# Two edits to a two-layer graph network kernel: paced gathers in layer 0, and messages moved from ScalarE to VectorE in layer 1

## The chip, the cores and the metric

The kernel runs on one core of one Trainium2 chip. The metric is the device time of the whole program in microseconds. Five engines work side by side and are ordered by semaphores alone: TensorE (PE), VectorE (DVE), ScalarE (ACT), GpSimd (POOL) and SyncE (SP). An instruction that waits for a semaphore holds up everything behind it on its own engine.

## What is computed

A graph of 12,500 nodes with 64 features each and 412,500 edges goes through two layers. Layer 0 takes a mean over each node's neighbours. Layer 1 weighs every edge with a small network and a sigmoid gate, and takes the sum and the maximum of the gated rows.

```python
h = relu(layernorm(x))
# layer 0: mean over neighbours
summed = segment_sum(h[src], dst); deg = segment_sum(1, dst)
x = x + relu(h @ W_self + summed / max(deg, 1) @ W_neigh + b)
h = relu(layernorm(x))
# layer 1: gated messages
xs = h[src]
e = sigmoid(relu(concat([xs, h[dst]]) @ We1 + be1) @ We2 + be2)
m = e * xs                                   # the message of an edge
m_sum, m_max = segment_sum(m, dst), segment_max(m, dst)
h2 = relu(concat([m_max, m_sum, h]) @ Wn1 + bn1)
x = x + h2 @ Wn2 + bn2 + h
```

## The kernel before, in words

Nodes are sorted by degree and cut into 98 tiles of 128; a tile's node lies on a partition. The edges of a node lie in *slots* (columns).

**Layer 0** counts, for a tile, how often each source node occurs, as a product of one-hot rows: VectorE writes the one-hot rows (`hot_rows`, eight calls for a pair of tiles, two instructions each, each counting up `s_hot`), TensorE multiplies them, ScalarE evicts the counts, TensorE multiplies these with the features. Beside this, POOL fetches rows of the finished part of layer 1's table `hA_table` for up to 12 slots a node ahead of time (`early_gather`: 24 indirect gathers a group, in the order of six pieces of four, into `extra_f`), from indices that VectorE has staged (`estage`), and SP stores each piece to `early_rows` in DRAM. In each half of a group POOL also scatters a finished tile's own rows (`own_rows_of`), for which it waits for ScalarE. The group for pair q-1 is staged by VectorE just before pair q. A last part of the early gathers (`early_rest`) comes after layer 0 with nothing beside it.

**Layer 1** goes through the tiles one after the other, those with most slots first. A tile's slots are worked in *chunks* of four: three early chunks, which ScalarE loads for the next tile with one DMA from `early_rows` (`load_early`, L1690), and then late chunks, whose rows POOL gathers one slot at a time (`gather_layer`) into a ring of 32 slots. SP passes on that four slots have landed (L894); ScalarE tells POOL that slots are free (`l1.used`). The order of one chunk w is written out by hand:

- VectorE: `pre_act` (L1441) adds the source's and the target's part; `maximum` (L1464) and `add` (L1473) take the messages of chunk w-2 into the running maximum and sum; `weigh` (L1447) and `score` (L1453) make the edge's score `z`. The order is pre, maximum, weigh, add, score.
- ScalarE: `messages_of` makes the sigmoid `gate` of chunk w (L1718) when `z` is there, and then the messages, four instructions of 128x64, one a slot (L1723).

A tile has its three early chunks, two late ones, a counted one, and the rest in a loop. In the second chunk's wake VectorE closes the tile before (`tile_end`); ScalarE and TensorE take its two products and its output from there, in between the gates, and only after the output's copy does ScalarE issue the next tile's early load. The output is scattered by POOL at the end.

Of the kernel before, what the change touches and what calls it, by code (L numbers as in the profile page):

```python
# [34 lines left out]
P = 128  # L35
# [31 lines left out]
SUBS = 4  # L67
SUB_PAIRS = PAIRS // SUBS
BANK_PAIRS = 4
PAIR_GROUPS = PAIRS // BANK_PAIRS  # L70
# [36 lines left out]
def gnn_kernel(nc, x, src, dst, w_self, w_neigh, b0, we1, be1, we2, be2, wn1, bn1, wn2, bn2, out):  # L107
# [61 lines left out]
    with ExitStack() as ctx:  # L169
# [390 lines left out]
        def _(pool):  # L560
# [83 lines left out]

            def early_gather(jj, c, ready):
# [13 lines left out]
                own_rows_of(jj * 2 + c, 1)  # L659
# [20 lines left out]
            for s in range(EPIECES):  # L680
# [10 lines left out]
            early_gather(TPAIRS // 2, 0, READY[-1])  # L691
            for g in range(GROUPS_L0, GROUPS_E):
# [214 lines left out]
        def _(v):  # L907
# [542 lines left out]
            def score(w):  # L1450
# [31 lines left out]

            def chunk(w, rows, i, older=True, first=False, counted=None):
# [19 lines left out]
            def tile(i, before_it, next_it):  # L1503
# [4 lines left out]
                earlier = before_it is not None  # L1508
                chunk(before, early_rows_of(i, 0), i, older=earlier)
                chunk(v.snap(before + 1), early_rows_of(i, 1), i, older=earlier)  # L1510
                if earlier:
                    tile_end(before_it, before)
                    wait_alone(v, s_ends, i * 2)
                for e in range(2, ECHUNKS):
                    chunk(v.snap(before + e), early_rows_of(i, e), i, first=e == 2)
                v.wait_ge(l1.landed, slots_before + SLOTS)
                chunk(v.snap(before + ECHUNKS), late_rows(slots_before), i, first=ECHUNKS == 2)
                slot_1 = v.snap(slots_before + first_late(slots), min_val=1, max_val=MAXCOLS)
                v.wait_ge(l1.landed, slot_1 + SLOTS)
                chunk(v.snap(before + (ECHUNKS + 1)), late_rows(slot_1), i)  # L1520
                slot_2 = v.snap(slot_1 + SLOTS, min_val=1, max_val=MAXCOLS)
                v.wait_ge(l1.landed, slot_2 + SLOTS)
                chunk(v.snap(before + (ECHUNKS + 2)), late_rows(slot_2), i,
                      counted=v.snap(first_late(slots), min_val=1, max_val=SLOTS))
                walk.go_on(slots, slots_before, n, before, next_it)
                with v.If(n > ECHUNKS + 3):
                    with v.Fori(ECHUNKS + 3, n) as c:
                        w = v.snap(before + c)
                        slot = v.snap(slot_1 + c * SLOTS - (ECHUNKS + 1) * SLOTS)
                        v.wait_ge(l1.landed, slot + SLOTS)  # L1530
                        chunk(w, late_rows(slot), i)

            v.sem_inc(s_acc, 3)
            v.sem_inc(s_cmax, 3)
# [16 lines left out]
            tile(T - 1, T - 2, None)  # L1551
            chunks = v.snap(walk.before, min_val=2, max_val=MAXCHUNKS)
            for k in range(2):
                maximum(v.snap(chunks + k), False)
# [10 lines left out]
        def _(act):  # L1565
# [148 lines left out]

            def messages_of(w, rows):

                act.wait_ge(s_z, w + 1)
                act.activation(gate[:, bass.ds(w & 1, 1), :], z[:, bass.ds(w & 1, 1), :], ACT.Sigmoid,  # L1718
                               bias=be2_col[:, 0:1]).then_inc(s_gate, 1)
                act.wait_ge(s_acc, w + 2)  # L1720
                act.wait_ge(s_gate, w + 1)
                for s in range(SLOTS):
                    last = act.activation(  # L1723
                        msg[:, bass.ds(w & 1, 1), s, :].rearrange("p a d -> p (a d)"), rows[:, s, 0:D], ACT.Copy,
                        scale=gate[:, bass.ds(w & 1, 1), s:s + 1].rearrange("p a s -> p (a s)"))
                last.then_inc(s_msg, 1)

# [23 lines left out]
            def tile(i, before_it, own_next, early_next, next_it):  # L1751
# [3 lines left out]
                if before_it is not None:  # L1755
                    h_copy(before_it)
                messages_of(act.snap(before + 1), early_rows_of(i, 1))
                if before_it is not None:
                    act.sem_inc(l1.used, SLOTS)
                messages_of(act.snap(before + 2), early_rows_of(i, 2) if ECHUNKS > 2 else late_rows(slots_before))  # L1760
                if before_it is not None:
# [4 lines left out]
                for e in range(3, ECHUNKS):  # L1766
                    messages_of(act.snap(before + e), early_rows_of(i, e))
                if ECHUNKS > 2:
                    messages_of(act.snap(before + ECHUNKS), late_rows(slots_before))
                if before_it is not None:  # L1770
# [3 lines left out]
                with act.Fori(0, first_late(slots)):  # L1774
                    act.sem_inc(l1.used, 1)
                messages_of(act.snap(before + (ECHUNKS + 1)), late_rows(slot_1))
                if before_it is not None:
# [9 lines left out]
                act.sem_inc(l1.used, SLOTS)  # L1787
                messages_of(act.snap(before + (ECHUNKS + 2)), late_rows(act.snap(slot_1 + SLOTS)))
                walk.go_on(slots, slots_before, n, before, next_it)
                with act.If(n > ECHUNKS + 3):  # L1790
                    with act.Fori(ECHUNKS + 3, n) as c:
                        w = act.snap(before + c)
                        done(w - 1)
                        act.sem_inc(l1.used, SLOTS)
                        messages_of(w, late_rows(act.snap(slot_1 + c * SLOTS - (ECHUNKS + 1) * SLOTS)))
                if next_it is not None:
                    messages_of(act.snap(before + n), early_rows_of(next_it, 0))
                    done(before + n)
# [4 lines left out]
            walk = Walk(act, "walk_act")  # L1803
            act.sem_inc(s_msg, 2)
            messages_of(0, early_rows_of(0, 0))
            tile(0, None, False, False, 1)
# [171 lines left out]
```

## Time and profile before

| what | value |
|---|---|
| time, median of 3 runs | 5430.75 us (5428.1 to 5432.65) |
| profiled execution, its own time | 5428.92 us |
| its span, first to last instruction | 5427.2 us |
| DVE busy | 4034.8 us (74%) |
| POOL busy | 3692.4 us (68%) |
| ACT busy | 2775.1 us (51%) |
| PE busy | 2010.1 us (37%) |
| ACT, message instructions L1723 (x3448) | 921.6 us |
| first late gather of layer 1 | 2448.4 us |
| last tile's end, then the output scatter | 5288 us |

A busy share of the whole span says little here, since layer 0 and layer 1 have different limits and the tiles of layer 1 get shorter as it goes on. The trace is therefore read by stretches that begin and end with tiles. A row of the timeline has the start, the duration and, in brackets, the engine's idle time before the instruction and what ended it; DVE instructions overlap a little at their ends, so what one adds is the distance of starts.

### The profile page before, as it was taken

What the parts mean: (1) busy time and instruction counts of PE and PEld (TensorE: products, weight loads), DVE (VectorE), ACT (ScalarE), POOL (GpSimd) and SP (SyncE); (2) the same over time, 40 slices, a digit from 0 to 9 for tenths busy, and PEclk for the clock granted to TensorE, in tenths of its full rate; (3) what the DMA queues carried; (4) which work ended last, traced back from release to release, by engine and by line L of the source; (5) the groups of instructions that cost most, each with busy time, mean ns of one, the idle gap of its engine ahead of it and who ended that gap; (6) DMA issues with size and microseconds to landing.
All of it is one profiled execution on the core that took longest, in us unless ns stands there. A gap on an engine that the chain in (4) does not pass through costs nothing.

```text
span 5427.2 us, 104517 instructions
## 1 busy us (share of the span) xinstructions
PE 2010.1 (37%) x18241; PEld 1773.2 (33%) x18241; DVE 4034.8 (74%) x8508; ACT 2775.1 (51%) x7285; POOL 3692.4 (68%) x3830
## 2 busy tenths in 40 slices
PE   0005899999999998000111111111111111111120
PEld 0004888888888888000000000111111111111110
DVE  6788788888888886006777778878888888887770
ACT  7304777888888886003444444444445445554440
POOL 5545217777777777767777777777777777766647
PEclk9999999999999999555555555555555555555555
DMA  6610315455554455453434444444444444443440
GB/s 211 166 24 27 42 53 174 161 161 158 163 160 160 158 163 167 157 156 100 125 113 123 125 123 123 125 132 124 135 133 133 135 138 140 143 129 126 124 99 24
DMA packets 491280, 696.11 MB, mean 128 GB/s; under 512 B 249885, under 2 KB 339843, under 8 KB 491163
## 3 DMA queue, kind: packets, MB, share of 16 engines
q0 software_dynamic: 181472, 381.28, 25.1%
q1 hardware_dynamic: 228085, 172.05, 10.3%
q10 hardware_dynamic: 81638, 141.95, 7.7%
q14 instruction: 69, 0.57, 0.0%
q8 instruction: 16, 0.26, 0.0%
HBM read 513.68 MB, written 163.18 MB: 125 GB/s over the span
## 4 chain that ended last, share of the span: by engine, by line
POOL 23%; PE 21%; issue 20%; DVE 15%; DMA 8%; ACT 6%; ACTq 4%; DVEq 2%; POOLq 0%; SPq 0%
POOL counts_f L579 17%; PE ps_acc L1864 10%; PE ps L1856 9%; DMA counts_f<-early_rows 5%; POOL extra_f L579 4%; ACT counts_f L1624 3%; DVE act_w L1447 3%; DMA counts_f<-hA_table,stage 2%; DVE pre L1441 2%; DVE run_max L1464 1%; ACT msg L1723 1%; DVE z L1453 1%; POOL out_dram L724 1%; DVE pre L1056 1%; ACTq L1723 1%
## 5 line engine op out<-in xcount | busy, mean ns | idle before, releaser
L579 POOL DMA_INDIRECT counts_f<-hA_table,stage x2144 | 2074.1, 967 | 786.1 <-issue 630.8
L1624 ACT ACTIVATE counts_f<-ps 128x784 bf16<-128x784 f32 x1568 | 1270.6, 823 | 465.0 <-PE ps L1856 383.2
L1441 DVE TENSOR_TENSOR pre<-counts_f,ps 128x512 f32 (+1 forms) x862 | 587.6, 682 | 821.2 <-SPq L894 320.3
L579 POOL DMA_INDIRECT extra_f<-hA_table,estage x984 | 933.3, 948 | 314.9 <-issue 309.6
L1723 ACT ACTIVATE msg<-counts_f,gate (+1 forms) x3448 | 921.6, 337 | 315.9 <-ACT gate L1718 293.8
L1864 PE MATMUL ps_acc<-pieces_f,counts_f 128*128 128x192 bf16 x9604 | 1018.0, 246 | 3.2 <-issue 3.2
L1864 PEld LDWEIGHTS ps_acc<-pieces_f,counts_f 128*128 128x128 bf16 x9604 | 883.0, 138 | 4.1 <-issue 3.8
L1856 PE MATMUL ps<-hot 128*128 128x196 bf16 x6272 | 819.3, 252 | 126.9 <-ACT counts_f L1624 107.4
L1935 PE MATMUL ps_acc<-ident,h_tile 128*64 128x128 f32 x98 | 38.5, 393 | 2203.9 <-DVE cat L1500 2203.9
L1718 ACT ACTIVATE gate<-z,be_col (+1 forms) x862 | 256.2, 297 | 1159.9 <-DVE z L1453 821.4
L1935 PEld LDWEIGHTS ps_acc<-ident,h_tile 128*64 128x64 f32 x98 | 12.5, 128 | 2220.0 <-issue 2220.0
L1283 DVE TENSOR_TENSOR hot<-ps_t,iota_hi 128x3136 bf16<-128x3136 bf16 x392 | 697.7, 1780 | 0.0
L1856 PEld LDWEIGHTS ps<-hot 128*128 128x128 bf16 x6272 | 534.0, 98 | 218.0 <-issue 190.3
L1447 DVE SCALAR_TENSOR_TENSOR act_w<-pre,ps 128x512 f32<-128x512 f32 x862 | 584.9, 679 | 0.1
L1453 DVE TENSOR_REDUCE z<-act_w 128x512 f32 x862 | 583.0, 676 | 0.5 <-DVE act_w L1447 0.5
L1283 DVE TENSOR_TENSOR hot<-ps_t,iota_lo 128x2048 bf16<-128x2048 bf16 x392 | 479.0, 1222 | 103.5 <-PE ps_t L1846 69.9
L1464 DVE TENSOR_TENSOR run_max<-run_max,msg 128x256 f32<-128x256 f32 x764 | 320.6, 420 | 5.8 <-ACT msg L1723 5.8
L637 POOL DMA_INDIRECT own_rows<-node x98 | 97.4, 994 | 276.9 <-ACT node L1635 232.4
L1473 DVE TENSOR_TENSOR run_sum<-run_sum,msg 128x256 f32<-128x256 f32 x666 | 277.9, 417 | 0.0
L579 POOL DMA_INDIRECT extra_f<-hA_table,pieces_of x192 | 181.7, 946 | 58.5 <-issue 58.5
L1940 PE MATMUL ps<-catT,w_n1a 128*128 128x128 f32 x196 | 75.1, 487 | 386.4 <-ACT hT L1745 341.5
L1940 PEld LDWEIGHTS ps<-catT,w_n1a 128*128 128x128 f32 x196 | 49.1, 311 | 422.7 <-issue 422.7
(231 smaller groups left out, 2851.2 us busy)
## 6 DMA issues: line engine op xcount, KB each, us to landing
early_rows<-extra_f SPq DMA_DIRECT2D x294, 384.0 KB, 3.0
counts_f<-early_rows ACTq DMA_DIRECT2D x98, 1152.0 KB
counts_f<-hA_table,stage POOLq DMA_INDIRECT x2144
counts_f<-counts_f SPq DMA_DIRECT2D x67, 288.0 KB, 2.6
extra_f<-hA_table,estage POOLq DMA_INDIRECT x984
own<-own_rows ACTq DMA_DIRECT2D x98, 130.0 KB
hA_table<-node ACTq DMA_DIRECT2D x98, 96.0 KB
ranked_rows<-zeros SPq DMA_DIRECT2D x1, 3724.0 KB, 48.2
```

What stands on the lines that cost most here:

```text
L579: return pool.indirect_dma_start(to, None, table, bass.IndirectOffsetOnAxis(ap=idx, axis=axis))
L1283: v.tensor_tensor(hot[:, s & 1, :, :, :], ids.unsqueeze(2).to_broadcast(shape), iota.unsqueeze(1).to_broadcast(shape), ALU.is_equal).then_ ...
L1441: v.tensor_tensor(pre[:, :, :], rows[:, :, D:WROW], ps_b[:, bass.ds(i & 1, 1), :].to_broadcast([P, SLOTS, H]), ALU.add).then_inc(s_pre, 1)
L1447: v.scalar_tensor_tensor(out=act_w[:, :, :], in0=pre[:, :, :], scalar=0.0, in1=bc_mid(ps_we2, SLOTS), op0=ALU.max, op1=ALU.mult).then_inc( ...
L1453: v.tensor_reduce(of_two(z, w).rearrange("p a s -> p (a s)"), act_w[:, :, :], AX.X, ALU.add).then_inc(s_z, 1)
L1464: v.tensor_tensor(run_max[:, :, :], run_max[:, :, :], messages(w), ALU.max).then_inc(s_cmax, 1)
L1473: v.tensor_tensor(run_sum[:, :, :], run_sum[:, :, :], messages(w), ALU.add).then_inc(s_acc, 1)
L1624: act.activation(counts[:, c, nodes, :].rearrange("p (b h) t -> p b (h t)", h=2), ps_pairs[g & 1][:, :].rearrange("p (b w) -> p b w", b=BA ...
L1718: act.activation(gate[:, bass.ds(w & 1, 1), :], z[:, bass.ds(w & 1, 1), :], ACT.Sigmoid, bias=be2_col[:, 0:1]).then_inc(s_gate, 1)
L1723: last = act.activation(msg[:, bass.ds(w & 1, 1), s, :].rearrange("p a d -> p (a d)"), rows[:, s, 0:D], ACT.Copy, scale=gate[:, bass.ds(w ...
L1856: last = pe.matmul(ps_pairs[g & 1][:, i * (BANK // 2):i * (BANK // 2) + 2 * T], hot_lo[:, (g // 4) & 1, at // 2, :, at % 2], hot_hi[:, (g ...
L1864: last = pe.matmul(ps_acc[c][:, 0:PIECES * D], counts[:, c, :, t], pieces[:, t, :], start=t == 0, stop=t == T - 1)
```

## The change

Layer 0: of a group's 24 early gathers each third (n = 0, 3, 6, ...) first waits for `s_hot`, that is until VectorE has written the n/3-th of the eight one-hot rows of the pair of tiles that runs when the group was staged. The one group that has no one-hot rows beside it is left as it was.

Layer 1: ScalarE makes only the gates (`gates_of`; before a gate it waits that the gate of two chunks ago has been used). VectorE makes the messages of chunk w-1 in one instruction of 128x256 (`message`), the rows times the gate, broadcast. The order of a chunk on VectorE is now pre, message of w-1, weigh, maximum and add of w-2, score. The slots are freed by ScalarE as before, when `s_msg` says that a chunk's messages are made.

```diff
+PACE = GROUP_PIECES * PIECE // (2 * SUBS)
...
                         n = e * PIECE + k
+                        if beside and n % PACE == 0:
+                            wait_alone(pool, s_hot, jj * (8 * SUBS) + ((c + 1) * (4 * SUBS) + 2 * (n // PACE)))
                         if n == half:
...
+            def message(w, rows):
+
+                v.wait_ge(s_gate, w)
+                v.tensor_tensor(messages(w - 1), rows[:, :, 0:D],
+                                of_two(gate, w - 1).rearrange("p a s -> p (a s)").unsqueeze(2).to_broadcast([P, SLOTS, D]),
+                                ALU.mult).then_inc(s_msg, 1)
...
                 pre_act(w, rows, i)
+                if rows_before is not None:
+                    message(w, rows_before)
+                weigh(w)
                 if older:
                     maximum(w, first)
-                weigh(w)
                 if older:
                     add(w, first, counted)
                 score(w)
...
-            def messages_of(w, rows):
-
+            def gates_of(w):
+
+                wait_alone(act, s_msg, w + 1)
                 act.wait_ge(s_z, w + 1)
                 act.activation(gate[:, bass.ds(w & 1, 1), :], z[:, bass.ds(w & 1, 1), :], ACT.Sigmoid,
                                bias=be2_col[:, 0:1]).then_inc(s_gate, 1)
-                act.wait_ge(s_acc, w + 2)
-                act.wait_ge(s_gate, w + 1)
-                for s in range(SLOTS):
-                    last = act.activation(
-                        msg[:, bass.ds(w & 1, 1), s, :].rearrange("p a d -> p (a d)"), rows[:, s, 0:D], ACT.Copy,
-                        scale=gate[:, bass.ds(w & 1, 1), s:s + 1].rearrange("p a s -> p (a s)"))
-                last.then_inc(s_msg, 1)
```

```order
L1441 TENSOR_TENSOR pre<-counts_f,ps 128x512
L1458 REGISTER_ALU
L1464 REGISTER_ALU [waits s_cmax,s_msg]
L1464 ISA
L1464 TENSOR_TENSOR run_max<-run_max,msg 128x256
L1447 SCALAR_TENSOR_TENSOR act_w<-pre,ps 128x512 [waits s_pre]
L1473 TENSOR_TENSOR run_sum<-run_sum,msg 128x256 [waits s_acc]
L1453 ISA [waits s_act]
L1453 TENSOR_REDUCE z<-act_w 128x4
```

The same place after:

```order
L1444 TENSOR_TENSOR pre<-counts_f,ps 128x512
L1462 ISA [waits s_gate]
L1462 TENSOR_TENSOR msg<-counts_f,gate 128x256
L1449 REGISTER_ALU
L1450 SCALAR_TENSOR_TENSOR act_w<-pre,ps 128x512 [waits s_pre]
L1474 REGISTER_ALU [waits s_cmax,s_msg]
L1474 ISA
L1474 TENSOR_TENSOR run_max<-run_max,msg 128x256
L1483 TENSOR_TENSOR run_sum<-run_sum,msg 128x256 [waits s_acc]
L1456 ISA [waits s_act]
L1456 TENSOR_REDUCE z<-act_w 128x4
```

The message stands between pre and weigh, behind a wait for ScalarE's gate; the maximum has moved behind weigh. In the loop over the rest of a tile's chunks more register work stands between that wait and the message (VectorE, after):

```order
L1461 REGISTER_ALU
L1462 REGISTER_ALU [waits s_gate]
L1462 REGISTER_ALU
L1462 ISA
L1462 REGISTER_ALU
L1462 ISA
L1462 TENSOR_TENSOR msg<-counts_f,gate 128x256
```

There four register instructions follow the one that waits; in a late chunk outside of the loop none does. On POOL, the begin of a group of early gathers before:

```order
L544 REGISTER_ALU [waits s_estage]
L579 DMA extra_f<-hA_table,estage 128x192 [waits s_ew0]
L579 DMA extra_f<-hA_table,estage 128x192 x3
L579 DMA extra_f<-hA_table,estage 128x192 [waits s_ew1]
L579 DMA extra_f<-hA_table,estage 128x192 x3
```

and after:

```order
L545 REGISTER_ALU [waits s_estage]
L545 REGISTER_ALU [waits s_ew0]
L580 DMA extra_f<-hA_table,estage 128x192 [waits s_hot]
L580 DMA extra_f<-hA_table,estage 128x192 x2
L545 REGISTER_ALU
L580 DMA extra_f<-hA_table,estage 128x192 [waits s_hot]
L580 DMA extra_f<-hA_table,estage 128x192 [waits s_ew1]
```

The order of the gathers is the same; each third has a wait more, and one register instruction ahead of it.

## Rows read from the trace of the kernel before

**Rows 1.** Busy time by stretch of layer 1: stretch, its length, then each engine's.

```profile
2443.00:3195.00 752.00, 79.45 (x252) 56.89 (x252) 548.85 (x1134) 307.21 (x1152) 568.32 (x586) 0.50 0.40 118
3195.00:3485.00 290.00, 39.72 (x126) 28.43 (x126) 237.96 (x495) 133.95 (x505) 220.53 (x229) 0.50 0.41 125
3485.00:4229.00 744.00, 114.80 (x364) 82.19 (x364) 623.08 (x1300) 350.23 (x1326) 565.45 (x587) 0.50 0.43 131
4229.00:4840.00 611.00, 110.37 (x350) 79.00 (x350) 534.79 (x1125) 302.40 (x1150) 456.39 (x476) 0.50 0.45 138
4840.00:5195.00 355.00, 66.22 (x210) 47.41 (x210) 281.59 (x601) 162.29 (x620) 220.51 (x226) 0.50 0.40 124
```

The engines in a row are PE, PEld, DVE, ACT and POOL, each with its number of instructions; then the clock share granted to PE, the DMA share and GB/s.

**Rows 2.** Stretches again, line L1441 (one instruction a chunk).

```profile
3485.00:4229.00 744.00, 159.44 (x234) 0.50 0.43 131
4229.00:4840.00 611.00, 136.13 (x200) 0.50 0.45 138
```

**Rows 3.** Stretches again, line L1497 (one instruction a tile).

```profile
3485.00:4229.00 744.00, 15.21 (x26) 0.50 0.43 131
4229.00:4840.00 611.00, 14.58 (x25) 0.50 0.45 138
```

**Rows 4.** Waits: of POOL from 2443 to 4735, then of DVE in three stretches.

```profile
POOL counts_f L579 <- issue: 538.8, 1700, 21.1
...
DVE pre L1441 <- SPq L894: 86.0, 30, 7.3
...
DVE pre L1441 <- DMA counts_f<-early_rows: 40.2, 22, 2.9
...
DVE pre L1441 <- DMA counts_f<-early_rows: 61.8, 16, 4.6
```

The sum in us, the number of waits and the longest. The DVE rows are of 3485 to 4229, 4229 to 4840 and 4840 to 5195.

**Rows 5.** Timeline of DVE and ACT in one tile of eight chunks.

```profile
4407.38 0.69 DVE L1441 TENSOR_TENSOR pre<-counts_f,ps 128x512 f32 x1 [0.50 <-issue]
...
4415.97 0.68 DVE L1441 TENSOR_TENSOR pre<-counts_f,ps 128x512 f32 x1
...
4416.56 0.42 DVE L1464 TENSOR_TENSOR run_max<-run_max,msg 128x256 f32<-128x256 f32 x1
...
4417.50 0.42 DVE L1473 TENSOR_TENSOR run_sum<-run_sum,msg 128x256 f32<-128x256 f32 x1
...
4417.83 0.68 DVE L1453 TENSOR_REDUCE z<-act_w 128x512 f32 x1
...
4418.43 0.68 DVE L1441 TENSOR_TENSOR pre<-counts_f,ps 128x512 f32 x1
4418.71 0.30 ACT L1718 ACTIVATE gate<-z,be_col  x1 [0.30 <-DVE z L1453]
...
4424.43 0.69 DVE L1441 TENSOR_TENSOR pre<-counts_f,ps 128x512 f32 x1 [0.55 <-issue]
4424.66 0.61 ACTq L1690 DMA_DIRECT2D counts_f<-early_rows  x1
...
4426.96 0.69 DVE L1441 TENSOR_TENSOR pre<-counts_f,ps 128x512 f32 x1
...
4431.33 0.69 DVE L1441 TENSOR_TENSOR pre<-counts_f,ps 128x512 f32 x1 [1.75 <-DMA counts_f<-early_rows]
```

**Rows 6.** Timeline where VectorE waits for ScalarE's messages.

```profile
4348.47 1.10 ACT L1723 ACTIVATE msg<-counts_f,gate  x4 [0.35 <-ACT gate L1718]
...
4349.79 0.43 DVE L1464 TENSOR_TENSOR run_max<-run_max,msg 128x256 f32<-128x256 f32 x1 [0.41 <-ACT msg L1723]
```

**Rows 7.** Timeline of a late gather that starts inside a maximum.

```profile
3505.95 0.42 DVE L1464 TENSOR_TENSOR run_max<-run_max,msg 128x256 f32<-128x256 f32 x1
3506.05 1.15 POOL L579 DMA_INDIRECT counts_f<-hA_table,stage  x1 [0.30 <-issue]
```

**Rows 8.** Timeline in layer 0: seventh one-hot rows; gather 21 of the group beside.

```profile
1523.55 1.78 DVE L1283 TENSOR_TENSOR hot<-ps_t,iota_hi 128x3136 bf16<-128x3136 bf16 x1
...
1538.23 0.94 POOL L579 DMA_INDIRECT extra_f<-hA_table,estage  x1 [0.30 <-issue]
```

More of the change, by code:

```diff
@@ L1481, in add, with chunk @@
                     ins.then_inc(s_acc, 1)
-            def chunk(w, rows, i, older=True, first=False, counted=None):
+            def chunk(w, rows, i, rows_before, older=True, first=False, counted=None):
                 pre_act(w, rows, i)
+                if rows_before is not None:
+                    message(w, rows_before)
+                weigh(w)
                 if older:
                     maximum(w, first)
-                weigh(w)
                 if older:
@@ L1508, in tile @@
                 earlier = before_it is not None
-                chunk(before, early_rows_of(i, 0), i, older=earlier)
-                chunk(v.snap(before + 1), early_rows_of(i, 1), i, older=earlier)
+                chunk(before, early_rows_of(i, 0), i,
+                      late_rows(v.snap(slots_before + (GROUP_COLS - SLOTS))) if earlier else None, older=earlier)
+                chunk(v.snap(before + 1), early_rows_of(i, 1), i, early_rows_of(i, 0), older=earlier)
                 if earlier:
@@ L1514, in tile @@
                 for e in range(2, ECHUNKS):
-                    chunk(v.snap(before + e), early_rows_of(i, e), i, first=e == 2)
+                    chunk(v.snap(before + e), early_rows_of(i, e), i, early_rows_of(i, e - 1), first=e == 2)
                 v.wait_ge(l1.landed, slots_before + SLOTS)
-                chunk(v.snap(before + ECHUNKS), late_rows(slots_before), i, first=ECHUNKS == 2)
+                chunk(v.snap(before + ECHUNKS), late_rows(slots_before), i, early_rows_of(i, ECHUNKS - 1),
+                      first=ECHUNKS == 2)
                 slot_1 = v.snap(slots_before + first_late(slots), min_val=1, max_val=MAXCOLS)
                 v.wait_ge(l1.landed, slot_1 + SLOTS)
-                chunk(v.snap(before + (ECHUNKS + 1)), late_rows(slot_1), i)
+                chunk(v.snap(before + (ECHUNKS + 1)), late_rows(slot_1), i, late_rows(slots_before))
                 slot_2 = v.snap(slot_1 + SLOTS, min_val=1, max_val=MAXCOLS)
                 v.wait_ge(l1.landed, slot_2 + SLOTS)
-                chunk(v.snap(before + (ECHUNKS + 2)), late_rows(slot_2), i,
+                chunk(v.snap(before + (ECHUNKS + 2)), late_rows(slot_2), i, late_rows(slot_1),
                       counted=v.snap(first_late(slots), min_val=1, max_val=SLOTS))
@@ L1530, in tile @@
                         v.wait_ge(l1.landed, slot + SLOTS)
-                        chunk(w, late_rows(slot), i)
+                        chunk(w, late_rows(slot), i, late_rows(v.snap(slot + (GROUP_COLS - SLOTS))))
+            v.sem_inc(s_msg, 2)
             v.sem_inc(s_acc, 3)
@@ L1552, in _ @@
             chunks = v.snap(walk.before, min_val=2, max_val=MAXCHUNKS)
+            slots_end = v.snap(walk.slots_before, min_val=2, max_val=MAXCOLS)
+            message(chunks, late_rows(v.snap(slots_end + (GROUP_COLS - SLOTS))))
             for k in range(2):
@@ L1756, in tile @@
                     h_copy(before_it)
-                messages_of(act.snap(before + 1), early_rows_of(i, 1))
+                gates_of(act.snap(before + 1))
                 if before_it is not None:
                     act.sem_inc(l1.used, SLOTS)
-                messages_of(act.snap(before + 2), early_rows_of(i, 2) if ECHUNKS > 2 else late_rows(slots_before))
+                gates_of(act.snap(before + 2))
                 if before_it is not None:
@@ L1766, in tile @@
                 for e in range(3, ECHUNKS):
-                    messages_of(act.snap(before + e), early_rows_of(i, e))
+                    gates_of(act.snap(before + e))
                 if ECHUNKS > 2:
-                    messages_of(act.snap(before + ECHUNKS), late_rows(slots_before))
+                    gates_of(act.snap(before + ECHUNKS))
                 if before_it is not None:
@@ L1775, in tile @@
                     act.sem_inc(l1.used, 1)
-                messages_of(act.snap(before + (ECHUNKS + 1)), late_rows(slot_1))
+                gates_of(act.snap(before + (ECHUNKS + 1)))
                 if before_it is not None:
@@ L1787, in tile @@
                 act.sem_inc(l1.used, SLOTS)
-                messages_of(act.snap(before + (ECHUNKS + 2)), late_rows(act.snap(slot_1 + SLOTS)))
+                gates_of(act.snap(before + (ECHUNKS + 2)))
                 walk.go_on(slots, slots_before, n, before, next_it)
@@ L1794, in tile @@
                         act.sem_inc(l1.used, SLOTS)
-                        messages_of(w, late_rows(act.snap(slot_1 + c * SLOTS - (ECHUNKS + 1) * SLOTS)))
+                        gates_of(w)
                 if next_it is not None:
-                    messages_of(act.snap(before + n), early_rows_of(next_it, 0))
+                    gates_of(act.snap(before + n))
                     done(before + n)
```

7 lines of the change are left out of this document (3 added, 4 removed).

## The prediction

> **What bounds the kernel now.** I read the stretches of layer 1 first, since the change touches each chunk there, then the waits in them, then one tile instruction by instruction, and last a place in layer 0.
>
> In the stretches up to 4229 [rows 1] POOL sets the pace: it starts a late gather every 1.27 us (290 / 229 and 744 / 587), has no wait but its own issue time up to 4735 [rows 4], and VectorE waits for landings (86.0 us from 3485 to 4229). A tile with few slots needs fewer gathers, but VectorE's work a tile shrinks by less, because the three early chunks stay; so VectorE catches up with POOL. From 4229 to 4840 the tiles have eight chunks (200 / 25 [rows 2, 3]) and take 24.4 us each; VectorE has work for 22.7 of them: the tile in [rows 5] runs from 4407.38 to 4431.33, 23.95 us, and ends with 1.75 us of idle time, of which 0.50 is the usual issue time at a tile's begin. The rest of the idle time there is a wait for the early rows (40.2 us in 25 tiles, 61.8 us in the next 15 [rows 4]), which ScalarE asks for only at 4424.66, 6.7 us before they are used. So there are three paces: POOL's, VectorE's close behind it, and the loop through the early load at the end. VectorE's margin is what the change spends.
>
> **Layer 0, the paced gathers: 0.** Eight waits a group, 40 groups. A wait costs only if the gather gets to it before the one-hot rows are there. In [rows 8] the gather with the latest of these waits (n = 21, for the seventh one-hot rows) starts at 1538.23; those rows were done at 1525.33, 12.9 us before. Gathers run almost half a pair of tiles behind the one-hot rows, because in each half group they stand behind a scatter of a tile that layer 0 has yet to finish; the group's first wait is met earlier still, at staging. Behind a late wait would be queued the group's other gathers, two scatters, SP's stores of the pieces and VectorE's next staging, but none is late. The two sequencer instructions of a wait lie in the 0.30 us of issue time between gathers, where the waits for `s_ew` lie already. I take 0; were each wait to cost 0.1 us, a group would cost 0.8 us, and as the groups end layer 0 a part of 32 us could show. Before that POOL's own waits for the scatters would have to be used up.
>
> **Layer 1, what ScalarE loses.** 3448 messages, four a chunk, are gone from it. It was the bound nowhere in [rows 1] (350 of 744 us busy), so this alone gives nothing, except where the copies and the early load stand behind messages (below).
>
> **Layer 1, what VectorE gains in work.** One instruction of 128x256 in f32 with both inputs in SBUF, a chunk. The nearest row is the running sum, same size and type: from its start to the next instruction's, 4417.50 to 4417.83, is 0.33 us [rows 5]. The rows read by the message are strided as `pre`'s are, which needs 0.59 us for double the elements (4415.97 to 4416.56), so the stride costs nothing. I take 0.335 a chunk.
>
> **The wait that comes with it.** The message of w-1 needs the gate of w-1, and that needs the score that ended just before. In [rows 5] z starts at 4417.83 and ends at 4418.51, the gate starts at 4418.71 and ends at 4419.01. VectorE goes on with pre at 4418.43 and would come to the message 0.59 later, at 4419.02: just as the gate ends. What is missing is the way back to VectorE: in [rows 6] the messages end at 4349.57 and the maximum that waits for them starts at 4349.79, 0.22 later, with two register instructions in between. Behind the waiting message stand weigh, maximum, sum and score, all of VectorE. In a chunk outside of the loop one register instruction fewer is in between; I take 0.17 there. In the loop three more than in [rows 6] are; I take 0.45. Both ends: 0 if the release is hidden, 0.35 and 0.65 if the wait also stops the sequencer from preparing what follows. The chunks that pay: of a tile's first six, four (not the first, whose message is long due, and not the third, before which the tile before is closed); of the loop's, all but the first, which has 0.55 us of issue time ahead of it (4424.43 [rows 5]).
>
> **VectorE's work a tile.** Before: 22.7 us for eight chunks, 2.5 (4424.43 to 4426.96) for one more. After, eight chunks: 22.7 + 8 x 0.335 + 4 x 0.17 + 0.45 = 26.5. Nine: 25.2 + 3.0 + 0.7 + 0.9 = 29.8. Ten: 27.7 + 3.35 + 0.7 + 1.35 = 33.1.
>
> **The sum, stretch by stretch [rows 1].**
> - 2443 to 3195, tiles of ten to sixteen chunks: still POOL's. One thing reaches POOL: a gather that starts inside an instruction of VectorE with both inputs in SBUF takes longer, 1.15 us against 0.95 [rows 7]. The two such instructions a chunk make the mean gather 0.97 (568.32 / 586), where one that is not held takes 0.94 to 0.95 ([rows 8] has one); a third adds half of the difference again, 0.012 x 586 = +7 (0 to +25).
> - 3195 to 3485, nine tiles of ten chunks: 9 x 33.1 = 298, +8.
> - 3485 to 4229, 26 tiles of nine chunks (234 / 26): 26 x 29.8 = 775, +31. VectorE is now slower than POOL (28.6 a tile).
> - 4229 to 4840, 25 tiles: 25 x 26.5 = 663, +52. The wait for early rows is covered by the new work.
> - 4840 to 5195, fifteen tiles of seven chunks, 23.7 each: VectorE's work becomes 20.2 + 2.35 + 0.7 = 23.2, less than the loop through the early load. In that loop three messages come in ahead of the third score (+1.0 and a wait of 0.2), and ScalarE's copies no longer stand behind a message (about -0.7 of the 1.06 and its 0.29 of waiting, since TensorE's part stays): +0.5 a tile, +7 (0 to +15).
> - The last four tiles, tile 97's end and the scatter: 0, perhaps -1.
>
> Together 7 + 8 + 31 + 52 + 7 = +105 us. On the profiled execution, 5428.92 (the span and 1.7 us around it), that is 5534; the median of the runs is 1.8 us higher, and I forecast **5536 us**.
>
> The Trainium skill, SBUF — State Buffer, section Who interferes with whom, says that a VectorE instruction with two SBUF inputs contends with a GpSimd instruction that reads SBUF, one of them blocking fully. The 1.15 us in [rows 7] agrees. By a full lock met once in each four gathers of the first stretch, at 0.2 us, that term would be +29 in place of +7, within the range.
>
> The Trainium skill, Perfetto Trace Analysis, section Optimizing Scalar/DVE Operations, says that with VectorE saturated one may move work to ScalarE; the change goes the other way. [rows 1] show VectorE at 84% (623 of 744) and ScalarE at 47% in the stretch where I expect the loss to begin, so the trace speaks for the rule here; the sum above does not use it.
>
> **The rivals.**
> - *The gate is always in time* (no release time shows). For it: the gate ends just as the message's turn comes. Against it: 0.22 us in [rows 6]. Then eight chunks are 25.4, +24 over 25 tiles; nine are 28.2, which is above POOL only for the shorter half of these 26 tiles, +14; ten stay with POOL; the loop at the end and POOL's term 0 to +14: 24 + 14 + 7 = +45, about **5475**.
> - *The wait is dearer*, 0.35 and 0.65, because the sequencer can't prepare ahead. Eight chunks 27.4 (+75), nine 30.9 (+60), ten 34.4 (+20), the rest +33: **5619**. For it: 0.55 us of issue time at places in [rows 5]; against: these are branches, and one semaphore wait a chunk is there already.
> - *Faster: the early load pays.* From 4229 on VectorE idles for early rows, and ScalarE, free of messages, could ask for them 0.7 us sooner in some 40 tiles: -28, **5403**. It decides at the message's price: the idle time is 1.6 us in a tile of eight chunks (40.2 / 25), so message and wait together must stay below 0.2 us a chunk. The 0.33 of a like instruction speaks against it.
> - *No change*: only if VectorE's added work went all into waits for POOL. It does up to 3195, not after, by the 22.7 of 24.4 us.
>
> **How the numbers follow.** My forecast's case (5510 to 5565) has 0.62, the gate in time 0.17, the dearer wait 0.14, the early load 0.04, no change 0.03. The range 5478 to 5610 leaves out the faster and unchanged cases (0.07) and the outer ends of the two others (some 0.1). About 0.2%, 11 us, is what a measurement of this kernel can tell from no change: faster 0.04, same 0.04 (with a little of the gate's case), slower 0.92.
>
> **What would show it.** Right: the first late gather still starts near 2448; line by line a message of about 0.42 us, 862 times, on VectorE; a short wait of VectorE for ScalarE's gate before most of them; tiles of eight chunks at 26.5 us, of nine at 29.8; POOL waiting for free slots long before 4735; no wait for early rows between 4229 and 4840. Wrong: starts of one-hot rows or gathers that shift in layer 0; no wait for the gate (the first rival); tiles of eight chunks at 24 us or less (the third); messages much longer than 0.42 us, since I took their price from another instruction.

## The result, and the profile after

The changed kernel takes 5521.31 us (median of 8 runs, 5518.56 to 5524.31), the kernel before in the same comparison 5431.92 us (8 runs, 5427.9 to 5435.62): a ratio of 1.0165, 95% interval 1.0154 to 1.0176, or +89.4 us. It is slower, and the time is inside the range, 15 us below the forecast. The profiled execution took 5523.94 us with a span of 5522.2, which is 95.0 us more than the span before; the profiled one lies 2.6 us above its kernel's median, that of the kernel before 3.0 below.

The same five stretches of tiles as in [rows 1], in the profile after; the columns are those of [rows 1]:

```profile
2449.00:3201.00 752.00, 79.48 (x252) 56.93 (x252) 630.12 (x1343) 87.58 (x320) 567.53 (x589) 0.50 0.40 118
3201.00:3499.00 298.00, 39.74 (x126) 28.45 (x126) 271.93 (x586) 38.71 (x145) 226.73 (x235) 0.50 0.41 124
3499.00:4274.00 775.00, 114.85 (x364) 82.21 (x364) 713.25 (x1535) 103.77 (x390) 565.25 (x587) 0.50 0.41 126
4274.00:4935.00 661.00, 110.41 (x350) 79.08 (x350) 614.51 (x1326) 92.65 (x351) 450.32 (x469) 0.50 0.41 126
4935.00:5292.00 357.00, 66.26 (x210) 47.45 (x210) 323.98 (x706) 51.21 (x196) 216.68 (x224) 0.50 0.40 123
```

VectorE (third number) is now at 92 to 93% in the third and fourth stretch (713.25 of 775, 614.51 of 661; before 84 and 88%); ScalarE has 104 us of work in the third where it had 350, and is idle for most of it. With the stretches cut at the first `pre` of a tile, to 0.1 us, the account is:

| tiles | before, us | after, us | a tile after | difference | predicted |
|---|---|---|---|---|---|
| 0 to 18 (ten to sixteen chunks) | 751.8 | 751.3 | 39.5 | -0.5 | +7 |
| 19 to 27 (ten) | 290.0 | 297.9 | 33.10 | +7.9 | +8 |
| 28 to 53 (nine) | 744.0 | 775.3 | 29.82 | +31.2 | +31 |
| 54 to 78 (eight) | 610.9 | 660.9 | 26.44 | +50.0 | +52 |
| 79 to 93 (seven) | 354.5 | 356.8 | 23.78 | +2.3 | +7 |
| 94 to 97, without the last tile's end | 93.0 | 94.2 | 23.5 | +1.2 | 0 |
| layer 1 begins later | 2443.4 | 2449.4 | | +6.0 | 0 |
| last tile's end to the end | 139.6 | 136.4 | | -3.2 | 0 to -1 |

Executions of one kernel differ in these rows too. The tiles of eight chunks take 611 to 617 us in the three profiles with VectorE's work as before (before, pacing alone, before again) and 661 in each of the three with that of the changed kernel (after, messages alone, after again), so the +50.0 can be 44 to 50; those of seven take 354 to 359 and 357 to 361.

The message's own group on the page after, and all instructions of its line with what ended the idle time before them (durations min, median, max in ns):

```profile
L1462 DVE TENSOR_TENSOR msg<-counts_f,gate (+1 forms) x862 | 368.0, 427 | 114.9 <-issue 79.6
```

```profile
L1462 DVE TENSOR_TENSOR msg<-counts_f,gate x862: 416/425/500, 2452.3 to 5383.9; - x172, 128x256 f32 x1
...
  issue: 79.6, 151
  ACT gate L1736: 1.0, 1
```

There are 862 messages of some 0.43 us, as like instructions in [rows 5] have, and their idle time is put down to "issue" and almost never to the gate. Whether the wait is there has to be read in the timeline. A tile of eight chunks after, from its counted chunk (the sixth) to the begin of the next tile; a row has start, duration, and in brackets the idle time before it:

```profile
4606.95 0.68 DVE L1444 TENSOR_TENSOR pre<-counts_f,ps 128x512 f32 x1
4607.24 0.30 ACT L1736 ACTIVATE gate<-z,be_col  x1 [2.38 <-DVE z L1456]
...
4607.68 0.42 DVE L1462 TENSOR_TENSOR msg<-counts_f,gate  x1
...
4608.02 0.68 DVE L1450 SCALAR_TENSOR_TENSOR act_w<-pre,ps 128x512 f32<-128x512 f32 x1
...
4610.62 0.30 ACT L1736 ACTIVATE gate<-z,be_col  x1 [2.78 <-DVE z L1456]
4610.83 0.69 DVE L1444 TENSOR_TENSOR pre<-counts_f,ps 128x512 f32 x1 [0.41 <-issue]
4611.57 0.42 DVE L1462 TENSOR_TENSOR msg<-counts_f,gate  x1
...
4613.78 0.68 DVE L1444 TENSOR_TENSOR pre<-counts_f,ps 128x512 f32 x1
4614.07 0.30 ACT L1736 ACTIVATE gate<-z,be_col  x1 [3.15 <-DVE z L1456]
4614.99 0.43 DVE L1462 TENSOR_TENSOR msg<-counts_f,gate  x1 [0.54 <-issue]
...
4617.53 0.69 DVE L1444 TENSOR_TENSOR pre<-counts_f,ps 128x512 f32 x1 [0.25 <-issue]
```

```profile
L1462 DVEq ALU_OP  x3: 40/40/45, 4614.4 to 4614.7; - x3
L1462 DVEq FUSED_REGOPS  x2: 75/87/99, 4614.6 to 4614.8; - x2
```

In the medians over the 25 tiles the message starts 0.14 to 0.17 us after the gate's end in the four waiting chunks outside of the loop, and 0.62 to 0.65 in both chunks of the loop. The first of these (4610.83) pays only 0.15 even so, where the prediction had nothing, since its gate ends 0.09 us after `pre` begins.

Waits of VectorE from 4274 to 4935, then from 4935 to 5292 (sum in us, times, longest):

```profile
DVE msg L1462 <- issue: 13.5, 25, 0.5
...
DVE pre L1444 <- SPq L897: 0.9, 1, 0.9
...
DVE pre L1444 <- DMA counts_f<-early_rows: 18.5, 15, 1.9
```

In the tiles of eight chunks the waits for early rows (40.2 us in [rows 4]) are gone. In those of seven 18.5 of the 61.8 us are left. POOL now waits for free slots long before 4735, as the prediction had it: 47.8 us in eleven waits of up to 5.1 for ScalarE's `l1.used` at L1798; no wait of POOL for ScalarE was longer than 0.3 there before.

### The profile page after: what moved, and what is told of

It reads as the page before. It is cut to its first block, busy times and chain, and to the rows that moved or that the text cites. A ratio compares the mean times of both kernels' runs of the same rounds, so it can differ in the third digit from the quotient of the medians.

```text
span 5522.2 us, 97561 instructions
## 1 busy us (share of the span) xinstructions
PE 2015.8 (37%) x18241; PEld 1778.9 (32%) x18241; DVE 4371.4 (79%) x9370; ACT 1866.8 (34%) x3837; POOL 3686.0 (67%) x3830
## 4 chain that ended last, share of the span: by engine, by line
DVE 32%; issue 21%; PE 20%; POOL 10%; DVEq 7%; ACT 5%; DMA 4%; ACTq 1%; POOLq 0%; SPq 0%
PE ps_acc L1874 10%; PE ps L1866 8%; DVE act_w L1450 7%; DVE pre L1444 6%; DVE z L1456 5%; POOL counts_f L580 5%; POOL extra_f L580 4%; ACT counts_f L1641 3%; DVE run_sum L1483 2%; DMA counts_f<-early_rows 2%; DVEq L1462 2%; DVEq L1444 1%; DVE run_max L1474 1%; DVEq L1474 1%; DVE msg L1462 1%
## 5 line engine op out<-in xcount | busy, mean ns | idle before, releaser
L1462 DVE TENSOR_TENSOR msg<-counts_f,gate (+1 forms) x862 | 368.0, 427 | 114.9 <-issue 79.6
L613 POOL DMA_INDIRECT ranked_rows<-extra_f,row_at x98 | 93.9, 959 | 110.9 <-DVE row_at L1141 81.3
```

Of the source, the lines that this page charges most:

```text
L1462: v.tensor_tensor(messages(w - 1), rows[:, :, 0:D], of_two(gate, w - 1).rearrange("p a s -> p (a s)").unsqueeze(2).to_broadcast([P, SLOTS, ...
```

## Experiments

Each time is compared with runs of the kernel before on the same chip, so the ratios are what is to be read. "Before" is 5442.17 us for the pacing alone, the messages alone, the message later and the early load in the kernel before, and 5437.39 us for the message twice, the early load in the changed kernel and both together.

**The pacing alone.** The kernel before with the added waits of the gathers:

```diff
+                        if beside and n % PACE == 0:
+                            wait_alone(pool, s_hot, jj * (8 * SUBS) + ((c + 1) * (4 * SUBS) + 2 * (n // PACE)))
```

> The kernel before with only the added waits of the early gathers on POOL; the messages stay on ScalarE. My theory: each wait is met 13 us before a gather comes to it, so the time is that of the kernel before, 5432 us, within 3 us, and the first late gather of layer 1 starts at 2448 us of the span as before. Rival: layer 1 of the changed kernel began 6.0 us later (2454.4 against 2448.4), and that is what the waits cost: then 5438 us here, with the first late gather at 2454.

Measured: 5441.94 us, ratio 1.0004 (0.9995 to 1.0013). The first late gather of layer 1, POOL's timeline of this kernel:

```profile
2448.34 0.95 POOL L580 DMA_INDIRECT counts_f<-hA_table,stage  x1 [21.39 <-issue]
```

It starts where it did before, 2448.4. The pacing costs nothing that this shows (by the interval at most 7 us), and the 6 us at layer 1's begin are not its doing.

**The messages alone.** The changed kernel without those two lines.

> The changed kernel without the added waits of the early gathers: VectorE makes the messages, ScalarE only the gates. My theory: 5521 us as with the whole change, within 3 us. Rival (the waits cost 6 us): 5515 us, and the first late gather of layer 1 starts near 2448 and not near 2454.

Measured: 5527.66 us, ratio 1.016 (1.0146 to 1.0174), that of the whole change. All of the loss is the messages'. The first late gather started at 2451.74, between the two places that were expected: 3 us late without any pacing.

**The message later in the chunk.** The same work in another order:

```diff
                 pre_act(w, rows, i)
-                if rows_before is not None:
-                    message(w, rows_before)
-                weigh(w)
                 if older:
                     maximum(w, first)
+                weigh(w)
+                if rows_before is not None:
+                    message(w, rows_before)
                 if older:
                     add(w, first, counted)
```

> The changed kernel, with the maximum and the message of a chunk exchanged on VectorE: pre, maximum, weigh, message, sum, score. The work is the same; the gate has 0.33 us (a maximum) and weigh's time more before the message needs it. My theory: of the change's cost some 1.1 us in a tile of eight chunks, 1.6 in one of nine and 2.0 in one of ten is the wait for the gate; without it 25.4 us for eight (25 tiles, -26), POOL's pace of 28.6 for nine (26 tiles, -30) and some 32.2 for ten (9 tiles, -8), together -64: 5457 us (5450 to 5475). Rival: the message costs its work wherever it stands, and the wait only shows time that would be lost elsewhere: 5521 us.

Measured: 5482.25 us, ratio 1.0078 (1.0064 to 1.0092): some 45 us less than the changed kernel, where 64 were expected. The last two chunks of a tile of eight in this kernel, VectorE's timeline:

```profile
4681.71 0.69 DVE L1444 TENSOR_TENSOR pre<-counts_f,ps 128x512 f32 x1 [0.25 <-issue]
4682.32 0.42 DVE L1474 TENSOR_TENSOR run_max<-run_max,msg 128x256 f32<-128x256 f32 x1
4682.65 0.68 DVE L1450 SCALAR_TENSOR_TENSOR act_w<-pre,ps 128x512 f32<-128x512 f32 x1
4683.25 0.42 DVE L1462 TENSOR_TENSOR msg<-counts_f,gate  x1
...
4684.52 0.68 DVE L1444 TENSOR_TENSOR pre<-counts_f,ps 128x512 f32 x1
...
4686.05 0.41 DVE L1462 TENSOR_TENSOR msg<-counts_f,gate  x1
```

The message follows weigh after 0.60 us in both chunks, without a gap, also in the loop's second chunk. Tiles of eight chunks take 25.01 us in place of 26.44: the wait was worth 1.43 us a tile, and 36 us over the 25 tiles. So the rival, that the message costs the same wherever it stands, is out. Those of nine take 29.10 (28.6 was expected), so 19 us came in place of 30, and the first nineteen tiles, where POOL sets the pace, became 11.3 us *longer* than before (763.1 against 751.8). POOL's gathers there, before, after, and here (count, busy us, mean ns):

```profile
L579 POOL DMA_INDIRECT counts_f<-hA_table,stage x586 | 568.6, 970 | 199.4 <-issue 192.7 <-ACTq L1794 3.7 <-ACTq L1787 1.2
```

```profile
L580 POOL DMA_INDIRECT counts_f<-hA_table,stage x589 | 568.2, 965 | 200.3 <-issue 195.5 <-ACTq L1785 2.7 <-ACTq L1805 1.8
```

```profile
L580 POOL DMA_INDIRECT counts_f<-hA_table,stage x587 | 580.4, 989 | 199.9 <-issue 195.9 <-ACTq L1805 2.4 <-ACTq L1785 1.2
```

With a third instruction of two SBUF inputs in each chunk the mean gather is shorter than before in one order (965 ns) and longer in the other (989 ns, +12 us of POOL's time). The timeline shows why. First the changed kernel, then this one:

```profile
2464.27 0.42 DVE L1462 TENSOR_TENSOR msg<-counts_f,gate 128x256 f32 x1
2464.36 1.15 POOL L580 DMA_INDIRECT counts_f<-hA_table,stage  x1 [0.30 <-issue]
...
2468.13 0.42 DVE L1474 TENSOR_TENSOR run_max<-run_max,msg 128x256 f32<-128x256 f32 x1
2468.33 1.04 POOL L580 DMA_INDIRECT counts_f<-hA_table,stage  x1 [0.30 <-issue]
```

```profile
2460.64 0.42 DVE L1474 TENSOR_TENSOR run_max<-run_max,msg 128x256 f32<-128x256 f32 x1
2460.77 1.10 POOL L580 DMA_INDIRECT counts_f<-hA_table,stage  x1 [0.30 <-issue]
...
2463.44 0.41 DVE L1474 TENSOR_TENSOR run_max<-run_max,msg 128x256 f32<-128x256 f32 x1
2463.45 1.22 POOL L580 DMA_INDIRECT counts_f<-hA_table,stage  x1 [0.30 <-issue]
```

An undisturbed gather takes 0.945 us. These four start 0.09, 0.20, 0.13 and 0.01 us into such an instruction and take 0.20, 0.09, 0.15 and 0.27 us longer: each sum is 0.28 to 0.29. A gather that starts in the instruction's first 0.29 us is held until then, and then takes its usual time; one that starts later or before is not held. (In a few cases, where the two start within some 0.05 us, it is VectorE's instruction that takes longer, 0.49 us in place of 0.42.) So what counts is not how many such instructions a chunk has but how many gathers happen to start at their begin: in tiles 0 to 18 it lengthens 16% of the gathers before, 13% after, 23% here (by over 0.04 us, counted over all of them in the trace), and 15% in the kernel with the message twice, which has four such instructions a chunk.

**The message twice.** A second multiplication like the message's, into a buffer of its own that nobody reads:

```diff
                 v.wait_ge(s_gate, w)
+                v.tensor_tensor(twice[:, :, :], rows[:, :, 0:D],
+                                of_two(gate, w - 1).rearrange("p a s -> p (a s)").unsqueeze(2).to_broadcast([P, SLOTS, D]),
+                                ALU.mult)
                 v.tensor_tensor(messages(w - 1), rows[:, :, 0:D],
```

> The changed kernel with one more instruction a chunk on VectorE: a second multiplication like the message, from the same inputs, into a buffer that nobody reads, ahead of the message and behind the same wait. It prices the instruction without a second wait. My theory, 0.335 us a chunk wherever VectorE sets the pace: 90 chunks in tiles 19 to 27, +30; 234 in tiles 28 to 53, +78; 200 in 54 to 78, +67; in the tiles of seven chunks +2.35 less some 0.6 of room, 15 x 1.75 = +26; in the first nineteen tiles POOL still sets most of the pace, 0 to +15. Together some +205 over the changed kernel, a ratio of 1.055 against before. Rival: the instruction costs its whole recorded 0.43 us, since a second one of its kind behind it can't overlap it: +265, a ratio of 1.066.

Measured: 5726.39 us, ratio 1.0531 (1.0516 to 1.0545), 202 us over the changed kernel by the spans (5724.7 against 5522.2). Tiles of ten, nine and eight chunks grew by 25.4, 65.3 and 57.0 us, which is 0.28 us a chunk in each (90, 234 and 200 chunks), those of seven by 27.7, the first nineteen by 22.1, the last four by 7.8. In the timeline the second instruction mostly stands 0.33 to 0.35 us before the first, so its price is as I took it; some 0.05 a chunk, 0.4 a tile of eight, comes back elsewhere. For 0.14 of that the place is seen, where the sequencer had been late and now is so by less: the message of a tile's last chunk, 1.21 us behind `pre` after, has its twin 1.07 behind it here. The rival's 0.43 is out. That the total came as expected (+205) is in part luck: the three stretches gave 27 us less than I had, the first nineteen and the last four tiles made up for it.

**The early load earlier, in the kernel before.** ScalarE issues the load at a tile's begin and not after the output's copy:

```diff
                 if before_it is not None:
                     h_copy(before_it)
+                if early_next:
+                    wait_alone(act, s_el, i * 16 + 16)
+                    load_early(i + 1, (i + 1) & 1)
...
-                if early_next:
-                    wait_alone(act, s_el, i * 16 + 16)
-                    load_early(i + 1, (i + 1) & 1)
```

> The kernel before, with one step of ScalarE moved: the load of the next tile's early rows is issued at a tile's begin, after the copy of h, and not after the copy of the outputs; the messages stay on ScalarE and the pacing waits are not in. My theory: the loop through the early load is what bounds the tiles of seven chunks (23.7 us each); without it VectorE's work of 20.2 us does, 15 x 3.5 = -52, and in the tiles of eight chunks POOL's pace of 18.8 x 1.27 = 23.9 us leaves 0.5 of the 24.4, -7 to -12 in all: 5370 us (5360 to 5390). First rival: all waits for early rows go, 40.2 + 61.8 us in these two stretches and 27 before them: 5305. Second rival: the load is hidden work only and another loop (outputs, TensorE's part) is as long: within 10 us of 5432.

Measured: 5347.95 us, ratio 0.9829 (0.9816 to 0.9843), faster than both kernels and below the expected 5360 to 5390. The tiles of seven chunks, all engines as in [rows 1], and VectorE's waits there:

```profile
4830.00:5133.00 303.00, 66.22 (x210) 47.42 (x210) 283.26 (x601) 160.97 (x616) 221.14 (x230) 0.50 0.50 147
```

```profile
DVE pre L1441 <- issue: 15.7, 31, 0.5
DVE pre L1441 <- DVE cat L1500: 4.3, 15, 0.3
```

No wait for early rows is left, and a tile takes 20.16 us in place of 23.63: VectorE's work, which the prediction had as 20.2. That is -52.0, as expected; the tiles of eight chunks give -9.9 and stay at 24.04, POOL's pace; the last four, which I had left out of the sum, another -20.6 (93.0 to 72.4). So the kernel before had a loop through the early load that the change neither used nor removed: after the change VectorE's new work stands in the same time.

**The early load earlier, in the changed kernel.** The same edit on top of the change.

> The changed kernel with the early load issued at a tile's begin, the step that took 92 us from the kernel before. My theory: with the messages on VectorE the loop through the early load has next to no room left, since VectorE's own work of 23.2 us fills 23.8 us of a tile of seven chunks; so 15 x 0.6 = -9, the last four tiles -2 to -6, and nothing before: 5 to 20 us less than the changed kernel, a ratio of 1.013 against before. Rival: the loop is as expensive as in the kernel before, 3.5 us a tile of seven chunks and 5 in each of the last four: -70, a ratio of 1.003.

Measured: 5491.48 us, ratio 1.01 (1.0084 to 1.0115), where 1.013 was expected: by the spans 33 us less than the changed kernel and not 5 to 20. Tiles of seven chunks take 22.93 us in place of 23.78 (-12.8 in all), the last four 82.9 in place of 94.2 (-11.3), all before them is the same within 1 us. That is 24 of the 33 us, and in the last four tiles twice what I had; 7.8 of the others are layer 1's earlier begin in this profile (2441.6), on which more below. The waits for early rows are gone, and VectorE idles 1.3 us a tile of seven in place of 2.1: its own work was indeed next behind the loop.

**Both.** Message behind weigh, and early load at a tile's begin.

> The changed kernel with both steps: message behind weigh, early load at a tile's begin. My theory: the tiles of eight chunks stay at 25.0 us (VectorE's work), one chunk costs some 2.8, so those of seven take 22.2 in place of 24.2, 15 x 2.0 = -30, and the last four some -8: about the time of the kernel before, a ratio of 1.001. Rival: the step gives here what it gave to the kernel before, -92: a ratio of 0.991.

Measured: 5443.63 us, ratio 1.0008 (0.9999 to 1.0017). Tiles of seven chunks take 22.19 us, those of eight 25.07, both as expected. With both losses mended the change is level with the kernel before, and 1.8% behind the kernel before with the early load alone: on VectorE the message's own work is not to be had for nothing.

**Each kernel again**, for the begin of layer 1.

> The changed kernel once more, unaltered, to see where its layer 1 begins. In the profiles so far the first late gather starts at 2448.4 (before), 2448.3 (pacing alone), 2448.5 (before with the early load), 2451.7 (messages alone), 2450.7 (message later), 2452.0 (message twice), 2446.9 (changed kernel with the early load) and 2454.4 (changed kernel). My theory: it differs from execution to execution of one program, so that it is at another place here, 1 us or more from 2454.4. Rival: it belongs to the program's code, and is at 2454.4 again within 0.5 us.

> The kernel before once more, unaltered. My theory: the first late gather lies elsewhere than 2448.4, by 0.5 us or more to either side, as another execution of the same program may. Rival: 2448.4 again within 0.5 us, as in three profiles of kernels that keep the messages on ScalarE, so that the place would belong to the program.

Measured: 5532.91 and 5438.3 us. The first late gather of the changed kernel, and that of the kernel before, started at

```profile
2457.00 0.94 POOL L580 DMA_INDIRECT counts_f<-hA_table,stage  x1 [21.33 <-issue]
```

and 2449.57. Neither is where it was (2454.36, 2448.42), so the place differs between executions of one program; it does so by 1.2 us in the kernel before and by 2.6 in the changed one. But all profiles with the messages on ScalarE lie between 2448.3 and 2449.6, and those with the messages on VectorE between 2446.9 and 2457.0. The shift is there by 500 us, in the first pairs of layer 0, and so ahead of any instruction that the change touches (the first paced gather starts at 798 us). TensorE's timeline there, before and after:

```profile
478.88 1.53 PE L1856 MATMUL ps<-hot 128*128 128x196 bf16 x8 [0.37 <-ACT counts_f L1624]
480.77 0.52 PE L1856 MATMUL ps<-hot 128*128 128x196 bf16 x4 [0.37 <-ACT counts_f L1624]
481.13 0.74 PE L1864 MATMUL ps_acc<-pieces_f,counts_f 128*128 128x192 bf16 x7
```

```profile
481.63 1.32 PE L1874 MATMUL ps_acc<-pieces_f,counts_f 128*128 128x192 bf16 x7
482.74 0.86 PE L1866 MATMUL ps<-hot 128*128 128x196 bf16 x4
```

The same products take 1.32 and 0.86 us in place of 0.74 and 0.52 until 485.17. The profile's clock says nothing of this stretch: the trace's first record of it begins at 480.4 us before and at 485.7 after, and the windows show 1.00 where there is none. A little later the changed kernel has a stretch with a record of 0.50, and the same products take the same 0.86 and 1.32 in it:

```profile
496.00:499.40 3.40, 3.40 (x24) 0.50 0.07 22
496.04 0.86 PE L1866 MATMUL ps<-hot 128*128 128x196 bf16 x4
496.69 1.32 PE L1874 MATMUL ps_acc<-pieces_f,counts_f 128*128 128x192 bf16 x7
```

0.50 is the lower of TensorE's two clock levels, 1.2 and not 2.4 GHz. So TensorE, which had hardly worked from 184 to 460 us and began its products at 463.6 and 463.7, ran at the lower level until about 480.5 before and about 485.5 after. This place too differs between executions of one program: the first record begins at 467.4 in the kernel before again and at 487.5 in the changed one again. The two latest begins of layer 1 (2454.4 and 2457.0) go with the two latest rises of the clock. That the rise alone moves layer 1 no run shows, and in the message-later kernel it does not (the rise at 471.4, but 0.50 again from 491.9, and layer 1 at 2450.7); why the rise comes when it does stays open.

## Why the prediction came out right, point by point

**Layer 0, the paced gathers: 0.** Right, by the run with the pacing alone. One of the prediction's signs of being wrong did come, starts in layer 0 that shift, by 6 us; but they shift before the first paced gather, and the pacing alone shifts none.

**Which pace rules where.** Right. POOL still sets the pace up to tile 18 (-0.5 us there), VectorE from there on, and the loop through the early load, barely, in the tiles of seven chunks. That the cover of the early wait in the tiles of eight chunks would go to the new work is what the gone wait of 40.2 us shows.

**The message's work, 0.335 us.** Right: 4614.99 to 4615.34 and 4607.68 to 4608.02 after, and 0.33 to 0.35 in the doubled run.

**The wait that comes with it.** The mechanism was right, by the message-later run. In the parts I was off: I gave the four waiting chunks 0.17 each and the loop's later chunks 0.45. In another tile of eight chunks (4697.0 to 4723.6) the first six and the loop's first chunk pay 0.18, 0.15, 0.02, 0.14, 0.12, 0.14 and 0.14 us, the tile's first chunk among them, whose gate also comes late, and the last pays 0.62. The sum is 1.51 us where I had 1.13. Against this VectorE idles less for issue at the loop's begin and the tile's (0.41 and 0.25 us in the rows above; 0.55 and 0.50 in [rows 5]), some 0.4 us. So 22.7 + 2.68 + 1.51 - 0.4 = 26.5, and 26.44 was measured: two misses of the same size that cancel.

**POOL's port, +7: wrong.** The three stretches in which I had VectorE rule came out at +89.1 where I had +91; of the 15 us that the forecast was too high, this term is the half. Tiles of seven chunks give 5 more, the distance of the profiled executions from the medians 4, the rest 4; layer 1's later begin, which I did not have, took 6 back, and that is luck. The step that failed is "a third adds half of the difference again". The price is set by where the gathers start, not by the number of instructions: -0.5 with this order, +11.3 with the same work in another order (+11.0 in the kernel with both steps). I had read the effect from one row, [rows 7], whose numbers (0.10 us into the maximum, 1.15 us long) already fit the hold until 0.29.

The Trainium skill, SBUF — State Buffer, section Who interferes with whom, says that the order of issue and not the shape of the operation decides who blocks. With this the gathers agree: the same instruction holds a gather that starts in its first 0.29 us and not one that began before it. The same section of the Trainium skill calls the lock an exclusive one; that it lasts for the whole instruction it says of VectorE's two-port modes, and how long it lasts for an instruction with two SBUF inputs it does not say. A hold for the whole instruction is not what these rows show: the instruction's records last 0.41 to 0.42 us, the hold ends at 0.29.

**Tiles of seven chunks, +7: too much.** +2.3, though executions of either kernel differ by as much here. I had three messages come in ahead of the third score and added their work to the loop. I take it that most of it went into the copies that no longer stand behind messages; no run shows that.

**The last four tiles and the end, 0 to -1.** +1.2 and -3.2: too small to follow up. **Layer 1's begin, 0:** +6.0, unforeseen, and not the change's pacing. It arises while TensorE's clock rises later in layer 0; why that is so stays open.

The rivals: the gate in time (5475) is out, since the wait is seen and its removal moved the time; the dearer wait (5619) is out, although in one chunk a tile it is as dear (0.62) as that rival had it; the early load is worth some 93 us in the kernel before (ratio 0.9829), but the change did not reach it, since message and wait took 0.33 and 0.19 us a chunk where 0.2 together was the limit. The "+33" for the rest in the dearer wait's sum is not worked out in the prediction.

## What to carry to other kernels

Taking work from an engine that is not the bound gives nothing; count what the receiving engine has left in each stage, and add the way there and back if the work now needs another engine's answer in the middle of its own chain. Put such an instruction where others still stand between the question and the answer: that alone gave half of the loss back. And where a wait shows in a stage, ask what issues the awaited transfer: here one load, asked for earlier in the tile, was worth about as much (1.7%) as the whole change cost.

## What the runs showed of the hardware

- A gather on POOL that starts within the first 0.29 us of a VectorE instruction of 128x256 in f32 with both inputs in SBUF is held until that point and then takes its usual 0.945 us; start and lengthening together have a median of 0.29 over the held gathers in the kernel before, in the changed one and in the message-later run alike.
- A semaphore from ScalarE lets VectorE begin 0.14 to 0.17 us after the gate's end; with four register instructions behind the wait it is 0.62 to 0.65 us, and the profile puts that down to "issue", not to ScalarE. With 0.93 us of other work between `pre` and the message, both vanish.
- Identical products of TensorE (four of 128x196) take 0.86 us at its lower clock level, as where the record says 0.50, and 0.52 at the upper. At the begin of layer 0 the lower level lasted until 467 to 488 us in the four profiles of the two kernels, from products that began at 464 to 466; no clock record covers that stretch, so the product's own time is what tells the level.
